# First loads in another order, tiles transposed by DMA, weights in pieces: one change to a linear-attention and FFN layer

## The edit

It touches four places. (1) Start: Wk, Wv and Wq are loaded as f32 in four pieces each through SyncE's queue, in the order x0, Wk, x1, Wv, x2, x3, and cast by VectorE and ScalarE (before: three casting loads on GpSimd's queue); the K bias is broadcast on the chip; the remaining constants and Wo are loaded later; K and V of tiles 0 to 3 are projected ahead of Q's fold, and Q runs three tiles behind K instead of two. (2) Tiles 8 to 63 of the first stage, and the normalised tiles of FFN blocks 1 to 31, are transposed by `dma_start_transpose` from SBUF to SBUF on SyncE's queue; the matmuls and the VectorE copies for them are gone. (3) W1 and W2 are fetched in quarters (32 pieces each, over tiles 16 to 47 and 20 to 51; before, 8 pieces each over tiles 12 to 19 and 20 to 27); the folded matrix is read back in four pieces, its chunks pass through six staging buffers in place of two, and its PSUM copies are shared by ScalarE and VectorE. (4) Between the stages, the front of block 0 is interleaved with the last six Q groups. In the fronts of the other blocks, the second tile's attention output moves one step forward.

```diff
-        t_wk = p.dma("G", "gk", seg3(stk, 8), rows(wk_n))
-        t_wv = p.dma("G", "gv", seg3(wv, 8), rows(wv_t))
-        t_wq = p.dma("G", "gq", seg3(stq, 8), rows(wq_n))
+        def load_w(name, k, dst, src, *w):
+            return p.dma("Y", f"{name}{k}", seg3(dst, 8)[:, 2 * k:2 * k + 2, :],
+                         rows(src)[:, 2 * k:2 * k + 2, :], *w)
+
+        def cast_w(k, dst, src, t_src):
+            a, b = (slice((2 * k + i) * D, (2 * k + i + 1) * D) for i in range(2))
+            return [p.V(lambda v: v.tensor_copy(out=dst[:, a], in_=src[:, a]), t_src),
+                    p.S(lambda s: s.copy(out=dst[:, b], in_=src[:, b]), t_src)]
...
+        t_x[0] = p.dma("Y", "x0", xr[0], xtile[0])
+        t_wk = [load_w("lk", k, wkf, wk_n) for k in range(4)]
+        t_x[1] = p.dma("Y", "x1", xr[1], xtile[1])
+        t_wv = [load_w("lv", k, wvf, wv_t) for k in range(4)]
+        for t in range(2, 4):
+            t_x[t] = p.dma("Y", f"x{t}", xr[t], xtile[t])
...
+        def ln_transpose_dma(t):
+            q = (t % 4) * 128
+            t_te[t] = p.emit("Y", lambda h: h.dma_start_transpose(
+                out=xnT[(t // 4) % 2][:, :, q:q + 128], in_=xn[t % 2]),
+                (t_xn[t], t_qmm.get(t // 4 - 2)), f"t{t % 2}", 16, False)
+            t_tp[t] = t_te[t]
...
+        t_wq = [load_w("lq", k, wqf, wq_n, *t_wkc[2 * k:2 * k + 2]) for k in range(4)]
...
+        def fr_t_dma(J, s2):
+            t_xt[(J, s2)] = t_xe[(J, s2)] = p.emit("Y", lambda h: h.dma_start_transpose(
+                out=xnF[J % 2][:, :, s2 * 128:s2 * 128 + 128], in_=xn2),
+                (t_xa[(J, s2)], t_w1mm.get((8 * (J - 2) + 7, 1)), t_kv[NT - 1], t_mk[BCORE - 1]),
+                f"t{s2}", 16, False)
...
+            if t == 3:
+                t_wqc = [x for k in range(4) for x in cast_w(k, stq, wqf, t_wq[k])]
+                for hf in range(2):
+                    t_fq = fold("q", hf, stq, wqp, (0, 1, 2, 3), t_wqc, "VS")
...
+            if t + 2 < 8:
+                ln_transpose(t + 2, t_te[t + 1])
+                ln_evac(t + 2)
+            elif t + 2 < NT:
+                ln_transpose_dma(t + 2)
...
+            if 16 <= t < 48:
+                i, k = divmod(t - 16, 4)
+                t_w1 = p.dma("G", "gw1", w1[:, i * FF + k * D:i * FF + k * D + D],
+                             w1_d[i * 128:i * 128 + 128, k * D:k * D + D], t_fq, t_fk, *t_wo, *t_wqc)
+            if 20 <= t < 52:
+                i = t - 20
+                t_w2 = p.dma("G", "gw2", w2scr[:, i * D:i * D + D], w2_d[i * 128:i * 128 + 128, :])
...
+        kv_acc(NT - 1)
+        kv_out(s)
+        last_q(2)
         fr_den(0)
-        t_kte[s] = kv_transpose(s, t_te[NT - 1])
+        last_q(3)
         for k in range(2):
             fr_bc(0, k)
             fr_qn(0, k)
...
-            if front and i == 5:
-                fr_o(J, 1)
-            if front and i == 7:
-                fr_xn(J, 1)
-                fr_t(J, 1)
...
             if front and i == 5:
                 fr_xn(J, 0)
+                fr_t_dma(J, 0)
+                fr_x2(J, 1)
             if front and i == 6:
-                fr_x2(J, 1)
-            if front and i == 7:
-                fr_te(J, 1)
+                fr_xn(J, 1)
+                fr_t_dma(J, 1)
...
-            if front and i == 6:
-                fr_sq2(J, 1)
-                fr_t(J, 0)
-                fr_te(J, 0)
```

More of the change, by code:

```diff
@@ L109, in build_program @@
     pbd_d = inp("pbd_d", [128, 128])
-    bkx_d = inp("bkx_d", [128, D])
+    bk_d = inp("bk_d", [128, 8])
     bq_d = inp("bq_d", [128, 8])
@@ L140, in build_program @@
         w1 = sb("w1", 0, 8 * FF, BF16)
-        stk = sb("stk", 0, 8 * D, BF16)
-        stq = sb("stq", 16, 8 * D, BF16)
+        wkf = sb("wkf", 0, 8 * D, F32)
+        wvf = sb("wvf", 32, 8 * D, F32)
+        wqf = sb("wqf", 0, 8 * D, F32)
+        stk = sb("stk", 96, 8 * D, BF16)
+        stq = sb("stq", 112, 8 * D, BF16)
         stwo = sb("stwo", 32, 8 * D, F32)
@@ L160, in build_program @@
         kvT = sb("kvT", 190.5, D, BF16)
-        mst = [sb(f"mst{i}", 192.5 + 2 * i, D, BF16) for i in range(2)]
+        mst = [sb(f"mst{i}", k, D, BF16) for i, k in enumerate((192.5, 194.5, 136, 138, 140, 142))]
         mskb = sb("mskb", 196.5, 128, BF16)
@@ L167, in build_program @@
         msk3 = sb("msk3", 197.875, 4, F32)
+        bkn = sb("bkn", 198, 8, F32)
         bkx = sb("bkx", 184.25, D, F32)
@@ L211, in chunks @@
             return ap.rearrange("p (c j) -> p c j", c=n)
-        for out, src in ((pbf, pbd_d), (idb, idb_d)):
-            t_c0 = p.dma("Y", "c0", out, src)
         t_x = {}
[L217 to L223, removed]
         rows = lambda a: a.rearrange("(c p) d -> p c d", p=128)
         seg3 = lambda a, n: a.rearrange("p (c d) -> p c d", c=n)
-        t_wk = p.dma("G", "gk", seg3(stk, 8), rows(wk_n))
-        t_wv = p.dma("G", "gv", seg3(wv, 8), rows(wv_t))
-        t_wq = p.dma("G", "gq", seg3(stq, 8), rows(wq_n))
+        def load_w(name, k, dst, src, *w):
[5 more added lines that the diff above has]
+                    p.S(lambda s: s.copy(out=dst[:, b], in_=src[:, b]), t_src)]
+        for out, src in ((pbf, pbd_d), (idb, idb_d), (bqn, bq_d), (bkn, bk_d)):
+            t_c0 = p.dma("Y", "c0", out, src)
+        t_x[0] = p.dma("Y", "x0", xr[0], xtile[0])
[4 more added lines that the diff above has]
+            t_x[t] = p.dma("Y", f"x{t}", xr[t], xtile[t])
         t_one = p.V(lambda v: v.memset(one, 1.0))
@@ L241, in build_program @@
         t_pbb = p.V(lambda v: v.tensor_copy(out=pbb, in_=pbf), t_pbf)
-        t_sel = p.dma("Y", "c2", sel[0:48], sel_d, t_z)
+        t_bkx = p.V(lambda v: v.tensor_copy(out=bkx.rearrange("p (c j) -> p c j", c=8),
+                                            in_=bkn.unsqueeze(2).to_broadcast([128, 8, 128])), t_c0)
         t_mv, t_rs, t_xn = {}, {}, {}
@@ L289, in ln_evac, with fold @@
                           t_tp[t], t_qmm.get(t // 4 - 2))
[L291 to L294, removed]
+        def ln_transpose_dma(t):
[4 more added lines that the diff above has]
+            t_tp[t] = t_te[t]
         t_fe = {}
-        def fold(name, src, dst, banks, t_src, ev, *w):
-            n = 0
+        def fold(name, hf, src, dst, banks, t_src, ev):
@@ L301, in fold @@
             for d in range(8):
[L302 to L316, removed]
@@ L317, in fold @@
-            return [t_fe[(name, k)] for k in range(n - len(banks), n)] , tt
+                n = hf * 8 + d
+                i = banks[n % len(banks)]
+                for c in range(4):
+                    o = (hf * 4 + c) * D + d * 128
+                    tt = p.T(lambda e, o=o, c=c, i=i: e.matmul(
+                        bk[i][:, c * 128:c * 128 + 128], lhsT=src[:, o:o + 128], rhs=pbb,
+                        start=(c == 0), stop=(c == 3)),
+                        *((*t_src[4 * hf:4 * hf + 4], t_pbb, *t_free.get(i, ())) if c == 0 else ()),
+                        sig=(c == 3))
@@ L319, in build_program @@
+                out = dst[:, d * D + hf * 512:d * D + hf * 512 + 512]
+                if ev[n % len(ev)] == "S":
+                    t_free[i] = [p.S(lambda s, out=out, i=i: s.copy(out=out, in_=bk[i]), tt)]
+                else:
+                    t_free[i] = [p.V(lambda v, out=out, i=i: v.tensor_copy(out=out, in_=bk[i]), tt)]
+                t_fe[name] = [*t_fe.get(name, ())[-1:], *t_free[i]]
+            return tt
+        t_free = {}
         t_bq = p.T(lambda e: e.matmul(bk[7][:, 0:8], lhsT=pbf, rhs=bqn, start=True, stop=True),
-                   t_pbf, t_c1, sig=True)
+                   t_pbf, t_c0, sig=True)
@@ L323, in build_program @@
                                                lhsT=bkx[:, c * 128:c * 128 + 128], rhs=pbf,
[L324 to L328, removed]
+                                               start=True, stop=True),
+                       *((t_bkx,) if c == 0 else ()), sig=(c == 7))
         t_bqe = p.V(lambda v: v.tensor_copy(out=bqn, in_=bk[7][:, 0:8]), t_bq)
@@ L333, in build_program, with split3 @@
                 op0=ALU.add), t_bk)
[L334 to L339, removed]
+        ln_aggr(0, *ln_stats(0))
+        ln_apply(0)
+        t_wkc = cast_w(0, stk, wkf, t_wk[0])
+        t_wkc += cast_w(1, stk, wkf, t_wk[1])
+        ln_transpose(0, None)
+        ln_evac(0)
+        t_wkc += cast_w(2, stk, wkf, t_wk[2])
+        fold("k", 0, stk, wkp, (0, 1, 2, 3), t_wkc, "SV")
+        t_wkc += cast_w(3, stk, wkf, t_wk[3])
+        t_fk = fold("k", 1, stk, wkp, (0, 1, 2, 3), t_wkc, "SV")
+        ln_aggr(1, *ln_stats(1))
+        ln_apply(1)
+        for t in range(4, 6):
+            load_x(t)
+        for out, src in ((msk3[64:67, 0:2], msk3_d), (bo3[64:67], bo3_d),
+                         (b23[64:67], b23_d), (b1s, b1_d),
+                         (mskb, mskb_d), (msk16, msk16_d.rearrange("p (c j) -> p c j", j=16))):
+            t_c1 = p.dma("Y", "c1", out, src)
+        t_sel = p.dma("Y", "c2", sel[0:48], sel_d, t_z)
```

(202 more changed lines are left out.)

6 lines of the change are left out of this document (2 added, 4 removed).

## The program it belongs to

```python
def _layernorm(x, axis=-1, eps=1e-5): ...             # no scale, no shift

def attn(x, Wq, bq, Wk, bk, Wv, bv, Wo, bo, P):        # 16 heads of 64
    Q, K, V = heads(x @ Wq.T + bq), heads(x @ Wk.T + bk), heads(x @ Wv.T + bv)
    Qf = relu(einsum('bhnd,fd->bhnf', Q * 64**-0.25, P)) + 1e-6
    Kf = relu(einsum('bhnd,fd->bhnf', K * 64**-0.25, P)) + 1e-6
    KV = einsum('bhnf,bhnd->bhfd', Kf, V)
    denom = einsum('bhnf,bhf->bhn', Qf, Kf.sum(axis=2)) + 1e-6
    out = einsum('bhnf,bhfd->bhnd', Qf, KV) / denom[..., None]
    return merge_heads(out) @ Wo.T + bo

def ffn(x, w1, b1, w2, b2):                            # 1024 -> 4096 -> 1024
    h = round8(x @ w1 + b1)                            # to multiples of 1/256
    h = round8(piecewise_linear_gelu(h))               # 33 breakpoints in [-4, 4]
    return round8(h @ w2 + b2)

x = x + _layernorm(attn(_layernorm(x), ...))
x = x + _layernorm(ffn(_layernorm(x), ...))
```

## Where the time went without the edit

| | |
|---|---|
| time, median of 3 runs | 3026.29 us |
| profiled execution: time / span of the slowest core | 3029.61 / 3027.8 us |
| busy TensorE / VectorE / ScalarE / GpSimd | 2893.1 / 2042.9 / 1730.2 / 444.1 us |
| chain that ended last | TensorE 93%, DMA 4%, issue 1%, another core or an unknown queue 1%, VectorE 1% |
| W1 matmuls (L697), W2 matmuls (L759) | 938.6 and 901.0 us |
| transposes (L279 first stage, L679 FFN) | 512 matmuls each, 39.3 and 39.4 us busy |
| plain DMA queue | 425.04 MB, 43.6% of 16 engines |

### Profiler output for the unedited kernel

The page is one execution under the profiler, slowest core; times in us unless marked ns, Lnnn a source line. Parts: engine busy times, 40 slices in busy tenths (PEclk is TensorE's granted clock), DMA queues, the critical chain, the costliest instruction groups (busy, mean ns, idle before and its releaser), DMA issues.

```text
span 3027.8 us, 48784 instructions; the slowest of 8 cores (3013.3 to 3027.8 us)
## 1 busy us (share of the span) xinstructions
PE 2893.1 (96%) x18638; PEld 1782.6 (59%) x18962; DVE 2042.9 (67%) x2745; ACT 1730.2 (57%) x2715; POOL 444.1 (15%) x1047
## 2 busy tenths in 40 slices
PE   2999889999969999999999999999999999999998
PEld 1544444444436666666666666666666666666665
DVE  4644334343247888887778888877787878777886
ACT  0222222223247777777676777676767667777766
POOL 0111111001001111111111111121111111211111
PEclk8999999999989999999999999999999999999999
DMA  9238962222144455454444555444455555454544
GB/s 212 60 89 153 158 110 75 91 63 90 34 141 155 157 176 184 161 188 161 160 161 164 176 176 188 161 160 161 161 173 179 183 170 166 153 162 166 172 158 151
DMA packets 156981, 451.24 MB, mean 149 GB/s; under 512 B 15516, under 2 KB 48412, under 8 KB 155218
## 3 DMA queue, kind: packets, MB, share of 16 engines
q1 hardware_dynamic: 148258, 425.04, 43.6%
q0 software_dynamic: 8496, 23.07, 5.8%
HBM read 412.40 MB, written 67.11 MB: 158 GB/s over the span
## 4 chain that ended last, share of the span: by engine, by line
PE 93%; DMA 4%; issue 1%; another core or an unknown queue 1%; DVE 1%; ACT 0%; POOL 0%; SPq 0%; POOLq 0%; ACTq 0%; DVEq 0%
PE bk L697 29%; PE bk L759 29%; PE bk L621 7%; PE bk L383 7%; PE bk L396 7%; PE bk L365 7%; DMA wv<-wv_t 2%; DMA mscr<-mst 1%; PE bk L583 1%; DMA qscr<-qst 1%; PE bk L617 1%; PE bk L679 1%; PE bk L415 1%; PE bk L754 1%; PE bk L599 1%
## 5 line engine op out<-in xcount | busy, mean ns | idle before, releaser
L697 PE MATMUL bk<-xnF,w 128*128 128x256 bf16 x8192 | 938.6, 273 | 1.0 <-DVE xnF L686 1.0
L759 PE MATMUL bk<-w2r,yb 128*128 128x512 bf16 x3904 | 901.0, 379 | 13.3 <-issue 4.7
L697 PEld LDWEIGHTS bk<-xnF,w 128*128 128x128 bf16 x8192 | 801.4, 98 | 135.7 <-issue 1.6
L710 ACT ACTIVATE kbuf<-bk,b1s 128x256 int32<-128x256 f32 x1024 | 428.2, 470 | 556.2 <-PE bk L697 554.7
L759 PEld LDWEIGHTS bk<-w2r,yb 128*128 128x128 bf16 x4096 | 397.0, 98 | 447.8 <-issue 6.5
L732 DVE TENSOR_TENSOR y1b<-y1b,y0b 128x1024 f32<-128x1024 f32 x256 | 313.1, 1223 | 344.1 <-ACT y1b L723 343.2
L740 DVE SCALAR_TENSOR_TENSOR jbi<-jbi,y0b 128x1024 f32<-128x1024 f32 x256 | 312.4, 1220 | 3.4
L736 DVE TENSOR_TENSOR jbi<-jbi,y1b 128x1024 f32<-128x1024 int32 x256 | 311.9, 1218 | 0.0
L716 ACT ACTIVATE segb<-kbuf,cst 128x1024 int32<-128x1024 int32 x256 | 294.3, 1150 | 8.6 <-ACT kbuf L710 0.3
L388 ACT CAST vt<-bk 128x512 bf16<-128x512 f32 x128 | 75.0, 586 | 379.2 <-PE bk L383 379.2
L723 ACT ACTIVATE y1b<-segb,cst 128x1024 f32<-128x1024 int32 x256 | 290.2, 1133 | 0.0
(11 more groups left out here) (116 smaller groups left out, 2418.0 us busy)
## 6 DMA issues: line engine op xcount, KB each, us to landing
w2r<-w2scr SPq DMA_DIRECT2D x512, 512.0 KB, 4.8
xr<-xin SPq DMA_DIRECT2D x128, 512.0 KB, 7.6
yout<-rr SPq DMA_DIRECT2D x64, 512.0 KB, 3.1
qscr<-qst SPq DMA_DIRECT2D x128, 128.0 KB, 1.9
qf<-qscr SPq DMA_DIRECT2D x32, 512.0 KB, 6.4
w<-w_d POOLq DMA_DIRECT2D x8, 1024.0 KB, 12.0
mscr<-mst SPq DMA_DIRECT2D x32, 256.0 KB, 2.0
w2scr<-w_d POOLq DMA_DIRECT2D x8, 1024.0 KB, 21.2
```

The source lines that it names most:

```text
L697: tt = p.T(lambda e, d=d, fc=fc, sub=sub: e.matmul(HB[a][:, sub * 256:sub * 256 + 256], lhsT=w1[:, d * FF + fc * 128:d * FF + fc * 128 + 1 ...
L710: t_k[(g, a)] = p.S(lambda s, sub=sub, fc=fc, o=o: s.activation(out=kbuf[g % 2][:, o:o + 256], in_=HB[a][:, sub * 256:sub * 256 + 256], fu ...
L759: tt = p.T(lambda e, f=f, pr=pr, n=n, s2=s2, hf=hf: e.matmul(ACC[n], lhsT=yb[q % 3][:, f * 256 + s2 * 128:f * 256 + s2 * 128 + 128], rhs=w ...
```

## Expected

The prediction took TensorE to bound 2100 us of the run, and loads and a serial chain its idle stretches. Savings of 53 + 21 + 10 + 20 = 104 us gave 2922 us, taken as 2925 us, range 2890 to 2985.

## On the chip

Change in run time: -3.5%.

The kernel after takes 2920.65 us (median) against 3027.4 us for the kernel before on the same chip: ratio 0.9645, 95% interval 0.9624 to 0.9667, about 107 us or 3.5% faster. The slowest core's profiled span went from 3027.8 to 2915.5 us, by 112.3 us. The medians are over all executions, of which a few ran at a lower granted clock on one half of the chip; ratios and comparisons leave those out, so a median can lie above what its ratio says.

A forecast was written before the change was run, and what follows sets the result against it.

The forecast's parts named there:

- Work taken off TensorE: First stage and FFN: 118 tiles' transposes at 0.45 us go from TensorE to DMA, saving 53 us.
- Weights slow and small: First stage, 300 to 460 us: W1 and W2 in small pieces over twice the time save 10 of 16 idle us.
- Start: First 80 us: six K and V projections of tiles 1 to 3 fit into the wait for Wq, saving about 21 us.
- Junction: Between stages: first Q block's 10.77 us wait and part of the norm chain hide behind six Q groups, saving about 20 us.
- The slower side: Both stages: DMA transposes landing in 15 us cost about 440 us, ending near 3365 us; slower by over 2%: chance 0.11.

## Review

### Why the prediction was right, and where its terms were not

The main cause of the 107 us is that the tiles' transposes left TensorE, together with loads of W1 and W2 at half the rate, without which the transposes by DMA do not land in time in the first stage: with both put back the span is 56.5 us longer. Ratios to the kernel before:

| | W1 and W2 slow, in small pieces | W1 and W2 fast, in big pieces |
|---|---|---|
| transposes by DMA | 0.9645 (the kernel after) | 0.983 |
| transposes on TensorE | 0.9807 | 0.9837 |

From both undone to both done is 1.9% of 3027 us, 58 us. DMA transposes alone, with the weights fast, give 2 us by the ratios, and slow weights alone 9 us; the intervals tell neither from nothing, but the spans (7.2 us) and TensorE's waits for Q's PSUM copies (5.9 us with the fast loads, none with the slow) bear the 9 out in the main. The 2 us are a difference of two larger numbers. In the FFN the DMA transposes save 27.3 us beside loads at the old rate (from first to last W1 matmul 2131.9 to 2104.6) as they save 27.6 at half of it. In the first stage, from K's projection of tile 4 to that of tile 63, they save 20.6 us beside loads at half the rate (679.7 to 659.1) and lose 28.1 at the old rate (687.6 to 715.7). With the kernel's first stage reading W1 and W2 at the old rate, a transpose took up to 24.8 us to land and TensorE waited 51.2 us for seven of them; with the slow loads it lands in 3.0 to 7.5 us, and TensorE waits 2.7 us for one in all. Small pieces at the old rate, ratio 0.9816, were nearly as bad (47.5 us of waits): the rate is the cause, not the piece, as far as tried (big pieces at the slow rate were not). This is in line with the Trainium skill, "DMA: Bandwidth & Descriptors", section "Queues, rings and completion order", which has each DMA engine take turns between its queues packet by packet; by that a transfer would slow with the load beside it rather than stand behind a whole piece. No trace here shows the turns themselves.

Point by point:

- **Work taken off TensorE, 53 us** (118 groups of transposes at 0.45 us). Right: with the transposes put back on TensorE alone, the span grew by 49.3 us, 27.6 in the FFN and 21.7 up to the first W1 matmul. The prediction took this saving as the transposes' own. For the FFN's half that holds; the first stage's half needs the slow weight loads, which the prediction priced by themselves.
- **Weights slow and small, 10 us** (they "crowd out other transfers less"). Mis-sized because taken alone: with TensorE's transposes these loads cost 9 us when fast, as predicted, but 56 us of span with DMA transposes. At the fast rate the pieces' size, which the prediction named beside their spread, made no difference.
- **Start, 21 us.** The size was off: 31 us net. The step that failed is "the same bytes must still arrive before Q, at about 200 GB/s". They are not the same bytes: before, Wo's 4 MB were issued at 13.1 us and landed ahead of Wq, with 1 MB of bias rows; after, Wo is issued from 79.2 us on, the K bias is 4 KB and the V bias is issued at 61.4 us. Wq had landed by 57 us instead of 75.0. The rate is mis-sized too: the profile counts a casting load by what it writes, so that Wk, Wv and Wq count 2 MB each before and 4 MB after, and its 201 and 241 GB/s over the first 80 us do not compare. With the f32 bytes read, an estimate from these rows, some 22.3 MB came up to Wq's landing before and 17.0 MB after, at 298 and 293 GB/s: the same rate over fewer bytes, and 5.3 MB at that rate are the 18 us by which Wq came earlier. The mechanism forecast, K and V fitted into the wait for Wq, is a smaller part: with Wq's casts and fold moved ahead of these projections 8.7 us were lost, not 17. By difference, some 22 us belong to the loads' order, their queue, Wo's later load and earlier folds together; these were not tried apart.
- **Junction, 20 us** (the wait for the first Q block and part of the norm chain, hidden behind six Q groups "each as long as a projection"). 17 us, counting the Q pair that moved in. The groups are half as long as taken: six of them in a row ran 10.52 us, 1.75 each, where a projection is 3.45, so it is in part luck that the size came close. With the six Q groups run one after the other ahead of the FFN's first front, instead of between its steps, the time from K of tile 63 to the first W1 matmul was 11.6 us longer, so the interleaving is most of it; the rest, some 6 us by difference, is left to the early Q load and the staging buffers. The wait for the second block's Q, 6.71 us, was not removed.
- **The slower side**, a transpose landing in 15 us instead of a few. It did not come about in the kernel after, but in the run with fast weights it did, at up to 24.8 us; there it cost about 50 us, not the 440 us forecast, since only tiles under the weight loads were late (the median over the stage was 3.9 us). In the FFN a transpose lands in 3.4 us (median), and TensorE never waited for one.

That the sum of 104 us met the 107 measured so closely is in part luck: the start was 10 us too low, the weights' 10 us were right only beside TensorE's transposes, the junction was 3 us too high, and some 7 us stood in no term. By the spans, of 112.3 us the pair gave 56.5 (2972.0 with both undone, 2915.5 after) and start and junction 48.4; for the last 7.4 us, the first stage from tile 4 to tile 63 is 9.9 us shorter with both undone than before (697.5 to 687.6) and the FFN 2.4 us longer (2129.5 to 2131.9). In the first stage TensorE waited 14.0 us for Q's PSUM copies before and 5.9 us with both undone; the staging buffers and the shared copies are in the latter, but their part was not tried apart.

### What to carry to other kernels

A tile's transposes, 0.45 us that TensorE does in order, cost just that where TensorE is the limit; handed to the DMA engines they are free only while they land within the step that they have, so look at the DMA share of the stretch first: here, at 0.75, they landed in time, at 0.96 and 1.02 they did not. Before giving the DMA queues something that the bounding engine waits for, spread out the bulk loads that nothing waits for yet. And price parts of a change together where they share a resource: here two parts gave 2 and 9 us alone and 58 us together. When GB/s of two kernels are compared, see first what the profile counts: a load that casts from f32 to bf16 counted half of what it read.

### What the runs showed of the hardware

- A DMA transpose of 128 x 1024 bf16 (256 KB) from SBUF to SBUF landed in 3.0 us at best and 3.4 us as a median beside the FFN's W2 stream. The Trainium skill, "DMA: Bandwidth & Descriptors", section "Latency and other measured facts", gives 261 GB/s for DMA transposes with a non-contiguous middle dimension, by which 256 KB would take an estimated 1.0 us; the time to landing here is three times that, so its size alone says little.
- Under a DMA share of 0.96 to 1.02 the same transfer took up to 24.8 and 26.0 us, while its median over the stage stayed below 4 us (3.9 and 3.8): the longest landing told of the trouble, the median did not. A part of it is the issue on SyncE's queue, which took up to 11.6 and 13.0 us for one transpose, against 3.3 at most in the kernel after.
- After such a wait of 11.06 us, K's projection ran 6.32 us in place of 3.6 at a granted clock of 0.56 (over 250 to 460 us the mean was 0.87), so a wait cost TensorE more than its idle time.
- The profile counts a casting load by what it writes: W1 and W2, 33.6 MB of f32 in DRAM, stand in the casting queue of the kernel after with 16.78 MB. Its line of HBM reads counts what is read: 412.40 MB before and 411.88 MB after, although three casting loads had become f32 loads.
